# A causal mask in four row groups, and softmax reciprocals carried through HBM, in a fused attention and mixture-of-experts kernel

## The chip, the cores and the metric

The kernel runs on one core of a Trainium2 chip. The metric is device time in microseconds (us). The kernel before took 909.91 us, the median of 3 runs (909.03 to 910.14).

## The reference, cut to what matters

32 sequences of 256 tokens, width 128, float32. Attention has 8 heads in 2 groups that share keys and values of rank 32; then come a layer norm, a mixing layer, a second norm and 8 experts of which each token takes 2. The part that the change touches:

```python
scores = jnp.einsum('bqhrd,bkhd->bhrqk', q, k) * scale
causal = jnp.tril(jnp.ones((Tq, Tq), dtype=bool))
scores = jnp.where(causal, scores, jnp.finfo(scores.dtype).min)
probs = jax.nn.softmax(scores, axis=-1)
y = jnp.einsum('bhrqk,bkhd->bqhrd', probs, v)
```

## The kernel before

The program has two long stages. The attention stage (up to about 550 us) takes one sequence ("item") per step, 32 items, as a pipeline written out by hand: in step b the engines work on items b+2 (transposed input), b+1 (keys, queries, scores), b, b-1, b-2 (output projection, first norm), b-3 and b-4 (mixing, second norm, router). Each engine runs its own in-order program; semaphores join them, and Python only sets the order. `in_fours` writes the first and last steps out and puts those between in a loop of four steps.

In one step TensorE (PE) does, in this order: `scores` for group 1 of item b, two of its three `fill`s (transposes of the exponents' arguments, line 655), `keys` (696), `values` of item b-1 (670, 674), `recips_to_columns` (748), the third `fill`, `queries` (706), `x2_to_columns` (796), `centred_to_columns` (776), `sums_to_rows` (735), and then `scores` for group 0 of item b+1, three fills, `values` of item b, logits and v (718, 722), `mixed` (786), `x_to_columns` (686) and `project_out` (765). `scores` is three parts: four products of 256 columns (634), one for each head, each in its own group of 32 array rows; four of 128 columns (638) in the same way; and four bfloat16 products of the whole array (641) that add the mask, identity times a 128x256 mask. The four heads' scores lie in four PSUM banks, `X`.

The softmax is normalized late. `values` also sums the exponentials, so that rows 32r to 32r+31 of `ys[:, parity, g, 1]` all hold head r's sums (ScalarE copies them out of PSUM, `keep_values`, line 937). Before, PE turned them so that tokens lie on partitions (`sums_to_rows`), VectorE (DVE) took 128x16 reciprocals (`reciprocals`, 1073), GpSimd (POOL) spread each over 32 columns (`recb`, 549), PE transposed them back (`recips_to_columns`), and DVE multiplied (`latents`, 1080, into `ylT`). The chain of item b-1 begins in step b and ends in step b+1.

The other four PSUM banks go round as a ring. `RING` lists its 18 users in PE's order; each waits until the reader of the fourth entry before it has read.

DVE's order in a step: row maxima `maxes` (1054, 1055) and `subtract` (1064, 1066) of group 1, `latents`, a piece of the routing, `reciprocals`, `maxes` and `subtract` of group 0 of the next item, then `router` (1091), `second_norm` (1113), `first_norm` (1122). The DMA queue of SyncE (SP) issues in a step one load of `xq` and one of `xr`; at step 2 it also issues the experts' weights, 4.5 MB (lines 375 to 377).

Of the kernel before, what the change touches and what calls it, by code (L numbers as in the profile page):

```python
# [14 lines left out]
P = 128  # L15
# [65 lines left out]
def build(nc, x, wq, wk_down, wv_down, wk_up, wv_up, wo, g1, be1, mix_w, mix_b, g2, be2, router_w, w1, b1, w2, b2, out):  # L81
# [17 lines left out]
    y_d = nc.dram_tensor("y_scratch", [2 * TOKENS, D], F32).ap()  # L99
    y_t = y_d.rearrange("(k n t p) d -> n p k t d", k=2, n=NB // 2, p=P)  # L100

    with ExitStack() as ctx:
# [7 lines left out]
        def sem(name):  # L110
# [9 lines left out]
        mask_bf = sb("mask_bf", [P, 2, P], BF16)  # L120
# [7 lines left out]
        pick = sb("pick", [P, REP])  # L128
# [27 lines left out]

        wq_sb = sb("wq_sb", [P, HEADS, P], part=setup)
# [5 lines left out]
        diff = sb("diff", [P, GROUPS, REP, 3 * P], part=attention)  # L163
        xq = sb("xq", [P, 2, QT, D], part=attention)
# [6 lines left out]
        probsT = sb("probsT", [P, GROUPS, 3, REP, P], part=attention)  # L171
        ys = sb("ys", [P, 2, GROUPS, 2, T], part=attention)
        recips = sb("recips", [P, GROUPS, QT, REP], part=attention)
        recb = sb("recb", [P, GROUPS, QT, REP, LAT], part=attention)
# [88 lines left out]
                 "fill_done exp_done pv_done yl_read sums_done rec_done rec_spread rst_done yl_scaled wvo_done "  # L263
# [19 lines left out]
        sums_done, rec_done, rec_spread, rst_done = (S[n] for n in "sums_done rec_done rec_spread rst_done".split())  # L283
# [19 lines left out]
        SET_DVE = 13  # L303
        CONSTS = 24
        LAG = dict(before=2, after=8, first=3)

        RING = ("f0 f1 k pv rst f2 q x2t ct sums", "f0 f1 pv f2 v m1 xt wvo")
        RING = [(name, half) for half in range(2) for name in RING[half].split()]

        def readers(name, half, b):  # L310
# [3 lines left out]
            if name == "pv":  # L314
# [3 lines left out]
                "ct": (ct_read, -3, 1, 1), "sums": (rec_done, -1, 1, 1), "rst": (yl_scaled, -2, 1, 1),  # L318
# [9 lines left out]
        def ring(name, half, b):  # L328

            i = RING.index((name, half))  # L330
            return R[(i + 2 * b.parity) % 4]
# [18 lines left out]
        def _(sp):  # L350
# [79 lines left out]
        def _(pool):  # L430
# [8 lines left out]
            const(pool.memset(mask_bf[:], 0.0))  # L439
# [7 lines left out]
            const(pool.memset(pick[:], 0.0))  # L447
# [6 lines left out]
            pool.wait_ge(const_ready, 16)  # L454
# [3 lines left out]
            for n in range(2):  # L458
                const(pool.affine_select(out=mask_bf[:, n], in_=mask_bf[:, n], compare_op=ALU.is_ge, fill=MASKED,
                                         base=0, pattern=[[-1, P]], channel_multiplier=1))  # L460
            const(pool.affine_select(out=pick[:], in_=pick[:], compare_op=ALU.not_equal, fill=1.0,
                                     base=0, pattern=[[-LAT, REP]], channel_multiplier=1))
# [6 lines left out]
            pool.wait_ge(const_ready, 23)  # L469
            pool.tensor_copy(ident_bf[:], ident[:]).then_inc(const_ready, 1)  # L470
# [30 lines left out]
            def step(b):  # L501
# [43 lines left out]
                c = b.shift(-1)  # L545
                if c.exists():
                    wait(pool, rec_done, c.n(1, 1))
                    wait(pool, rst_done, c.n(1))
                    pool.tensor_copy(recb[:], recips[:].unsqueeze(4).broadcast_to([P, GROUPS, QT, REP, LAT])  # L549
                                     ).then_inc(rec_spread, 1)  # L550
# [35 lines left out]
        def _(pe):  # L586
# [28 lines left out]
            pe.wait_ge(set_dve, 8)  # L615
# [6 lines left out]
            def scores(c, g):  # L622
# [103 lines left out]
            def sums_to_rows(c, b):  # L726
                if not c.exists():
                    return
                o = ring("sums", 0, b)
                ring_free(pe, "sums", 0, b)  # L730
                wait(pe, yl_read, c.n(2, 2))
                for g in range(GROUPS):
                    for t in range(QT):
                        at = (g * QT + t) * REP
                        ins = mm(o[:, at:at + REP], ys[:, c.parity, g, 1, t * P:(t + 1) * P], pick[:],  # L735
                                 start=True, stop=True)
                ins.then_inc(sums_done, 1)

            def recips_to_columns(c, b):
                if not c.exists():  # L740
                    return
                o = ring("rst", 0, b)
                ring_free(pe, "rst", 0, b)
                wait(pe, rec_spread, c.n(1, 1))
                for g in range(GROUPS):
                    for t in range(QT):
                        at = g * T + t * P
                        ins = tr(o[:, at:at + P], recb[:, g, t].rearrange("p r l -> p (r l)"), ident[:])
                ins.then_inc(rst_done, 1)

# [60 lines left out]
            def step(b):  # L811
# [537 lines left out]
```

## Time and profile before

| | |
|---|---|
| profiled execution: its time, its span | 910.16 us, 908.4 us |
| PE busy | 759.9 us, 84% |
| DVE busy | 620.5 us, 68% |
| ACT (ScalarE) busy | 521.2 us, 57% |
| POOL busy | 510.4 us, 56% |
| granted TensorE clock, mean | 0.913 |

Each engine's busy time is that of its instructions; PE's ends are modelled, so PE is best read by the distance between the starts of two groups of its instructions. A wait is printed as the idle time ahead of an instruction and what ended it. In a timeline neighbouring instructions of one line are merged, and xN counts them. A float32 product stands in the trace as two passes, so four of them are x8.

### The profile page before, as it was taken

To read this page: it belongs to the slowest core of one execution; us is meant where nothing else is said; L and a number is where in the kernel's file an instruction comes from. 1 tells how busy PE (TensorE), PEld (TensorE's weight loads), DVE (VectorE), ACT (ScalarE), POOL (GpSimd) and SP (SyncE) were. 2 spreads that over 40 slices of the span, in tenths; PEclk is the share of its full clock that TensorE was granted. 3 is DMA by queue.
4 is the path that set the end of the run, shared out by engine and by line. 5 is a ranking of instruction groups with operands and counts; after the bars stand their busy time and mean duration, and the time that the engine had idled before them with its cause. 6 is when DMAs were issued, how large, how long until landed. Compare 5 with 4: busy or idle time off the path is not lost.

```text
span 908.4 us, 27697 instructions
## 1 busy us (share of the span) xinstructions
PE 759.9 (84%) x7873; PEld 671.1 (74%) x7874; DVE 620.5 (68%) x2207; ACT 521.2 (57%) x1295; POOL 510.4 (56%) x756
## 2 busy tenths in 40 slices
PE   5799999999999999999999760699999999993000
PEld 4677878888878888888887650699999999993000
DVE  1355588878787878787877457377777777674564
ACT  1466766666666666666666111566766667661433
POOL 1002435676767766677667777255555555555553
PEclk9999999999999999999999655799999999997555
DMA  4006000111110111111010002222222222222664
GB/s 122 19 14 233 13 25 19 46 36 43 32 42 29 41 32 38 37 34 43 28 32 28 27 25 92 64 78 78 67 79 73 79 70 71 71 76 75 173 175 138
DMA packets 79736, 56.76 MB, mean 62 GB/s; under 512 B 8386, under 2 KB 73257, under 8 KB 79672
## 3 DMA queue, kind: packets, MB, share of 16 engines
q1 hardware_dynamic: 70968, 38.90, 15.5%
q0 software_dynamic: 8704, 17.06, 5.6%
q8 instruction: 33, 0.54, 0.2%
q14 instruction: 31, 0.25, 0.1%
HBM read 32.53 MB, written 24.44 MB: 63 GB/s over the span
## 4 chain that ended last, share of the span: by engine, by line
PE 63%; DVE 10%; issue 9%; POOL 8%; ACT 5%; DMA 3%; SPq 1%; POOLq 0%; DVEq 0%; ACTq 0%
PE bank L875 14%; PE bank L655 6%; PE scores L864 4%; PE scores L863 4%; PE scores L865 4%; PE scores L634 4%; PE bank L670 3%; PE scores L641 3%; POOL queue_scratch L496 3%; PE bank L674 3%; PE bank L696 3%; PE bank L765 2%; PE bank L735 2%; PE bank L706 2%; DMA yv<-y_scratch 2%
## 5 line engine op out<-in xcount | busy, mean ns | idle before, releaser
L561 POOL DMA_INDIRECT y_scratch<-yb,dest x144 | 139.9, 971 | 120.5 <-DVE gate_b L1278 95.2
L911 ACT ACTIVATE probsT<-bank 128x512 f32<-128x512 f32 x192 | 110.0, 607 | 122.4 <-PE bank L655 121.9
L991 ACT ACTIVATE hT<-scores,b_cur 128x256 f32<-128x256 f32 x288 | 113.1, 475 | 76.3 <-PE scores L865 76.3
L875 PE MATMUL bank<-w_sb,hT 128*128 x1152 | 140.2, 275 | 0.0
L875 PEld LDWEIGHTS bank<-w_sb,hT 128*128 128x128 f32 x1152 | 134.2, 192 | 0.0
L655 PE MATMUL bank<-ident,diff 128*128 128x128 f32 x768 | 107.5, 277 | 0.0
L921 ACT ACTIVATE diff<-scores,negm 128x256 f32<-128x256 f32 (+1 forms) x256 | 86.9, 423 | 31.4 <-DVE negm L1055 31.1
L1054 DVE TENSOR_REDUCE negm<-scores 128x4 f32<-128x1024 f32 x64 | 77.7, 1213 | 30.9 <-PE scores L641 30.6
L655 PEld LDWEIGHTS bank<-ident,diff 128*128 128x128 f32 x768 | 87.2, 142 | 7.5 <-issue 6.5
L863 PE MATMUL scores<-zT_hi,w_cur 128*128 128x256 f32 x288 | 88.0, 305 | 0.0
L864 PE MATMUL scores<-zT_lo,w_cur 128*128 128x256 f32 x288 | 82.3, 286 | 0.0
L865 PE MATMUL scores<-zT_hi,w_cur 128*128 128x256 f32 x288 | 81.5, 283 | 0.0
L496 POOL DMA_INDIRECT queue_scratch<-rows_all,slots x64 | 65.5, 1024 | 22.0 <-issue 22.0
L496 POOL DMA_INDIRECT queue_scratch<-stage,slots x64 | 65.8, 1028 | 20.7 <-issue 20.7
L1284 DVE CAST w_cur<-w_sb 128x512 fp32r x72 | 33.6, 466 | 51.2 <-issue 34.8
L670 PE MATMUL bank<-probsT,v_sb 128*32 128x256 f32 (+1 forms) x1024 | 66.6, 332 | 1.0 <-DVE a_sb L1122 1.0
L674 PE MATMUL bank<-probsT,ones_col 128*32 128x256 f32 (+1 forms) x1024 | 65.1, 326 | 0.0
L512 POOL TENSOR_TENSOR cen<-a_sb,mv 128x256 f32<-128x256 f32 x32 | 19.5, 610 | 79.9 <-DVE mv L1102 72.5
L1010 ACT ACTIVATE o_sb<-acc,nb,r 128x128 f32<-128x128 f32 x64 | 26.3, 482 | 56.7 <-POOL nb L580 56.7
L864 PEld LDWEIGHTS scores<-zT_lo,w_cur 128*128 128x128 f32 x288 | 55.8, 194 | 0.0
L865 PEld LDWEIGHTS scores<-zT_hi,w_cur 128*128 128x128 f32 x288 | 55.6, 193 | 0.0
L549 POOL COPY recb<-recips 128x512 f32<-128x512 f32 x32 | 20.1, 628 | 63.2 <-DVE recips L1073 63.2
(203 smaller groups left out, 1872.9 us busy)
## 6 DMA issues: line engine op xcount, KB each, us to landing
xb<-queue_scratch SPq DMA_DIRECT2D x72, 132.0 KB, 2.2
yv<-y_scratch SPq DMA_DIRECT2D x32, 256.0 KB, 3.2
xq<-in_L_attn_x SPq DMA_DIRECT2D x32, 128.0 KB, 2.4
xr<-in_L_attn_x SPq DMA_DIRECT2D x32, 128.0 KB, 2.1
out<-o_sb SPq DMA_DIRECT2D x16, 256.0 KB, 2.4
y_scratch<-yb,dest POOLq DMA_INDIRECT x144
queue_scratch<-pad_rows SPq DMA_DIRECT2D x16, 132.0 KB, 2.8
w_sb<-in_L_ffn_w SPq DMA_DIRECT2D x1, 2048.0 KB, 8.5
```

Of the source, the lines that this page charges most:

```text
L496: pool.indirect_dma_start(out=queue_d, out_offset=bass.IndirectOffsetOnAxis(ap=slots[:, q.parity, k, t:t + 1], axis=0), in_=row, in_offset ...
L561: pool.indirect_dma_start(out=y_d, out_offset=bass.IndirectOffsetOnAxis(ap=dest[:, p, m:m + 1], axis=0), in_=yb[:, p, m, :], in_offset=Non ...
L655: ins = tr(o[:, r * P:(r + 1) * P], diff[:, g, r, at:at + P], ident[:])
L670: mm(o[LAT * r:LAT * (r + 1), at:T], v_sb[:, p, n, g, :], pt, start=first, stop=not first, skip_group_check=True)
L674: ins = mm(o[LAT * r:LAT * (r + 1), T + at:2 * T], ones_col[:], pt, start=False, stop=not first, skip_group_check=True)
L863: mm(o, hi, zT_hi[:, p], start=True, stop=False)
L864: mm(o, hi, zT_lo[:, p], start=False, stop=False)
L865: ins = mm(o, lo, zT_hi[:, p], start=False, stop=True)
L875: ins = mm(bank[4 + p][:, m * P:(m + 1) * P], hT[:, p, f, m * P:(m + 1) * P], w2_sb[:, bass.ds(e, 1), f, :].rearrange("p e d -> p (e d)"), ...
L911: nc.scalar.activation(probsT[:, g, f].rearrange("p r k -> p (r k)"), ring(f"f{f}", g, c)[:], ACT.Exp).then_inc(exp_done, 1)
L921: ins = nc.scalar.activation(diff[:, g, r, at:at + n], X[:, r, at:at + n], ACT.Identity, bias=negm[:, g, t, r:r + 1])
L991: nc.scalar.activation(hT[:, p, f, :], bank[2 * p + f // 2][:, (f % 2) * BLOCK:(f % 2 + 1) * BLOCK], ACT.Silu, bias=b1_cur[:, p, f:f + 1]) ...
```

## The change

Two parts. The mask is added in 16 small products a group instead of 4 large ones: the 32 rows of row group r hold a part of the mask for 32 of the 128 columns (`mask_bf[lat, i]`, 32x128, is the stationary operand) and a 32x64 selection matrix moves (`chunk_bf`); chunk i is added for all four heads, each in its own row group and PSUM bank. `s_done` now counts each of the last four products. The mask's table is made at the start by four DVE instructions out of `ahead`, and `chunk_bf` by eight copies of POOL.

The reciprocals go by DMA. SP stores the sums of 4 partitions into HBM (8 KB), loads them back as 128x16, and after DVE's reciprocal stores them (128 rows of 64 bytes) and loads each head's 2 KB back 32 times, in four DMAs. PE's `sums_to_rows` and `recips_to_columns` and POOL's `recb` are gone, and two users leave the ring. DVE's `reciprocals` moves behind `subtract` of the next item.

```diff
+                c = i.shift(-1)
+                if c.exists():
+                    wait_apart(sp, yl_read, c.n(2, 2), S["apart_sp"])
+                    sp.dma_start(sums_d, ys[0:P:LAT, c.parity, :, 1, :]).then_inc(sums_out, 16)
+                    wait_apart(sp, sums_out, c.n(16, 16), S["apart_sp"])
+                    sp.dma_start(sums[:], sums_d.rearrange("r g t -> (r g t)").rearrange("(p s) -> p s", p=P)
+                                 ).then_inc(sums_in, 16)
+                    wait_apart(sp, rec_done, c.n(1, 1), S["apart_sp"])
+                    sp.dma_start(recips_d.rearrange("r g t -> (r g t)").rearrange("(p s) -> p s", p=P), recips[:]
+                                 ).then_inc(rec_out, 16)
+                    wait_apart(sp, rec_out, c.n(16, 16), S["apart_sp"])
+                    wait_apart(sp, yl_scaled, c.n(1), S["apart_sp"])
+                    for r in range(REP):
+                        sp.dma_start(rec_bc[LAT * r:LAT * (r + 1)], recips_d[r].partition_broadcast(LAT)
+                                     ).then_inc(rec_in, 16)
...
-        RING = ("f0 f1 k pv rst f2 q x2t ct sums", "f0 f1 pv f2 v m1 xt wvo")
+        RING = ("f0 f1 k pv f2 q x2t ct", "f0 f1 pv f2 v m1 xt wvo")
...
-                for r in range(REP):
-                    ins = mm(X[:, r, P:T + P], ident_bf[:], mask_bf[:].rearrange("p n k -> p (n k)"),
-                             start=False, stop=True, skip_group_check=True)
-                ins.then_inc(s_done, 1)
+                for i in range(REP):
+                    for r in range(REP):
+                        lat = slice(LAT * r, LAT * (r + 1))
+                        o = X[:, r, P:T + P].rearrange("p (n k) -> p n k", n=2)[:, :, LAT * i:LAT * (i + 1)]
+                        ins = mm(o, mask_bf[lat, i], chunk_bf[lat], start=False, stop=i == REP - 1,
+                                 skip_group_check=True)
+                        if i == REP - 1:
+                            ins.then_inc(s_done, 1)
...
+            for r in range(REP):
+                rows = slice(LAT * r, LAT * (r + 1))
+                link(v.tensor_scalar(mask_bf[rows], ahead[rows], float(-LAT * r), MASKED, ALU.is_lt, ALU.mult))
...
-                recips_to_columns(b.shift(-2), b)
...
-                sums_to_rows(b.shift(-1), b)
...
-                reciprocals(b.shift(-1), b)
 
                 maxes(b.shift(1), 0)
                 subtract(b.shift(1), 0)
+                reciprocals(b.shift(-1))
```

PE between `values` of item b-1 and the next `scores`, before:

```order
202 L674 MATMUL bank<-probsT,ones_col 32x128 x4
203 L748 MATMUL bank<-ident,recb 128x128 [waits rec_spread,exp_done]
204 L748 MATMUL bank<-ident,recb 128x128 x3
205 L655 MATMUL bank<-ident,diff 128x128 [waits exp_done]
206 L655 MATMUL bank<-ident,diff 128x128 x3
207 L706 MATMUL bank<-xT,absq 128x256 [waits k_read]
208 L706 MATMUL bank<-xT,absq 128x256
209 L796 MATMUL bank<-ident,x 128x128 [waits b_dve,yl_read]
210 L796 MATMUL bank<-ident,x 128x128
211 L776 MATMUL bank<-ident,cen 128x128 [waits a_pool,yl_scaled]
212 L776 MATMUL bank<-ident,cen 128x128
213 L735 MATMUL bank<-pick,ys 128x4 [waits yl_read,exp_done]
```

The same place in the changed kernel, up to the mask (its line 655 is the mask, 670 the fills, 721 `queries`, 786 and 766 the two transposes, 645 and 649 the scores):

```order
193 L689 MATMUL bank<-probsT,ones_col 32x128 x4
194 L670 MATMUL bank<-ident,diff 128x128 [waits exp_done]
195 L670 MATMUL bank<-ident,diff 128x128 x3
196 L721 MATMUL bank<-xT,absq 128x256 [waits exp_done]
197 L721 MATMUL bank<-xT,absq 128x256
198 L786 MATMUL bank<-ident,x 128x128 [waits b_dve,k_read]
199 L786 MATMUL bank<-ident,x 128x128
200 L766 MATMUL bank<-ident,cen 128x128 [waits a_pool,yl_read]
201 L766 MATMUL bank<-ident,cen 128x128
202 L645 MATMUL scores<-k_sb,q_sb 128x256 [waits k_read,q_read,sub_dve,sub_act]
...
204 L649 MATMUL scores<-k_sb,q_sb 128x128 x4
205 L655 MATMUL scores<-chunk_bf,mask_bf 128x2x32 x16
```

The two turns of the reciprocals are gone, and the wait for ScalarE's copy of `ys` (`yl_read`) has moved from `x2_to_columns` to `centred_to_columns`.

SP's queue around step 2 in the changed kernel, from the reciprocals of one item over the weights to those of the next:

```order
31 L381 DMA recips_scratch<-recips 128x16 [waits rec_done]
32 L386 DMA rec_bc<-recips_scratch 32x512 [waits rec_out,yl_scaled]
33 L386 DMA rec_bc<-recips_scratch 32x512 x3
34 L391 DMA xr<-in_L_attn_x 128x2x128 [waits a_dve]
35 L394 DMA w_sb<-in_L_ffn_w 128x8x512
36 L395 DMA w_sb<-in_L_ffn_w 128x32x128
37 L396 DMA b_bc<-in_L_ffn_b 128x1024
38 L372 DMA xq<-in_L_attn_x 128x2x128 [waits xt_done]
39 L376 DMA sums_scratch<-ys 8x1x256 [waits yl_read]
40 L378 DMA sums<-sums_scratch 128x16 [waits sums_out]
41 L381 DMA recips_scratch<-recips 128x16 [waits rec_done]
```

Seven small DMAs of each item now stand in the one queue that also carries `xq`, `xr` and, once, the weights.

## Rows read from the trace of the kernel before

**Rows 1.** The page: busy time, share of the span and instructions of each engine

```profile
PE 759.9 (84%) x7873; PEld 671.1 (74%) x7874; DVE 620.5 (68%) x2207; ACT 521.2 (57%) x1295; POOL 510.4 (56%) x756
```

**Rows 2.** Busy time by engine in one stretch, then granted clock, DMA share, GB/s

```profile
159.65:486.49 326.84, 324.78 (x3849) 268.95 (x3848) 263.89 (x837) 216.03 (x538) 230.27 (x361) 1.00 0.12 36
```

**Rows 3.** PE in order of time (start, us, engine, line): four starts of scores

```profile
56.29 0.71 PE L634 MATMUL scores<-k_sb,q_sb 32*128 32x256 f32 x8
...
159.65 0.71 PE L634 MATMUL scores<-k_sb,q_sb 32*128 32x256 f32 x8
...
174.19 0.71 PE L634 MATMUL scores<-k_sb,q_sb 32*128 32x256 f32 x8
...
486.49 0.71 PE L634 MATMUL scores<-k_sb,q_sb 32*128 32x256 f32 x8
```

**Rows 4.** PE in order of time, pieces of one step

```profile
312.35 0.66 PE L748 MATMUL bank<-ident,recb 128*128 128x128 f32 x4
312.85 0.60 PE L655 MATMUL bank<-ident,diff 128*128 128x128 f32 x4
...
314.58 0.95 PE L735 MATMUL bank<-pick,ys 128*128 128x4 f32 x8
315.47 0.71 PE L634 MATMUL scores<-k_sb,q_sb 32*128 32x256 f32 x8
316.00 0.40 PE L638 MATMUL scores<-k_sb,q_sb 32*128 32x128 f32 x8
316.34 0.61 PE L641 MATMUL scores<-mask_bf,ident_bf 128*128 128x256 bf16 x4
316.79 1.04 PE L655 MATMUL bank<-ident,diff 128*128 128x128 f32 x8
```

**Rows 5.** Waits of DVE, 159 to 486 us: us in total, times, longest

```profile
DVE logits L1091 <- ACT v_sb L931: 33.4, 22, 1.6
...
DVE negm L1054 <- PE scores L641: 1.6, 3, 0.5
```

**Rows 6.** DVE in order of time, one step and the start of the next

```profile
325.88 1.21 DVE L1054 TENSOR_REDUCE negm<-scores 128x4 f32<-128x1024 f32 x1
...
332.57 0.25 DVE L1073 RECIPROCAL recips<-bank 128x16 f32<-128x16 f32 x1
...
335.28 0.41 DVE L1066 TENSOR_TENSOR diff<-scores,negm 128x256 f32<-128x256 f32 x1
337.30 0.36 DVE L1091 SCALAR_TENSOR_TENSOR logits<-bank,r,rb 128x8 f32<-128x8 f32 x2 [1.60 <-ACT v_sb L931]
...
340.66 1.23 DVE L1054 TENSOR_REDUCE negm<-scores 128x4 f32<-128x1024 f32 x1
...
343.54 0.68 DVE L1080 TENSOR_TENSOR ylT<-bank,ys 128x512 f32<-128x512 f32 x1
```

**Rows 7.** ACT in order of time: the sums' copy in that step

```profile
329.07 0.60 ACT L937 COPY ys<-bank 128x512 f32<-128x512 f32 x1
```

**Rows 8.** POOL in order of time: its last work for DVE's second norm

```profile
334.57 0.73 POOL L542 TENSOR_TENSOR x1c<-x,c 128x256 f32<-128x256 f32 x1 [0.18 <-POOL x L539]
```

**Rows 9.** DMA issues: times, KB each, median us from issue to landing

```profile
xr<-in_L_attn_x SPq DMA_DIRECT2D x32, 128.0 KB, 2.1
...
queue_scratch<-pad_rows SPq DMA_DIRECT2D x16, 132.0 KB, 2.8
...
b_bc<-in_L_ffn_b SPq DMA_DIRECT2D x1, 512.0 KB, 14.2
```

**Rows 10.** SP's issues in order of time: a small one, and the last of the weights

```profile
1.68 0.42 SPq L353 DMA_DIRECT2D up_sb<-in_L_attn_wv_up  x1
...
73.32 9.54 SPq L377 DMA_DIRECT2D b_bc<-in_L_ffn_b  x1
```

**Rows 11.** DVE in order of time: one row of the step with the weights

```profile
82.49 0.41 DVE L1066 TENSOR_TENSOR diff<-scores,negm 128x256 f32<-128x256 f32 x1
```

**Rows 12.** DVE in order of time, set-up

```profile
13.26 0.42 DVE L1040 TENSOR_SCALAR absq<-bank 128x256 f32<-128x256 f32 x1 [1.07 <-PE bank L605]
```

More of the change, by code:

```diff
@@ L155, in build @@
         absq = sb("absq", [P, HEADS, LAT])
+        ahead = sb("ahead", [P, REP, P], part=setup)
         wq_sb = sb("wq_sb", [P, HEADS, P], part=setup)
@@ L163, in build @@
         diff = sb("diff", [P, GROUPS, REP, 3 * P], part=attention)
+        probsT = sb("probsT", [P, GROUPS, 3, REP, P], part=attention)
         xq = sb("xq", [P, 2, QT, D], part=attention)
@@ L170, in build @@
         negm = sb("negm", [P, GROUPS, QT, REP], part=attention)
-        probsT = sb("probsT", [P, GROUPS, 3, REP, P], part=attention)
         ys = sb("ys", [P, 2, GROUPS, 2, T], part=attention)
-        recips = sb("recips", [P, GROUPS, QT, REP], part=attention)
-        recb = sb("recb", [P, GROUPS, QT, REP, LAT], part=attention)
+        sums = sb("sums", [P, REP * GROUPS * T // P], part=attention)
+        recips = sb("recips", [P, REP * GROUPS * T // P], part=attention)
+        rec_bc = sb("rec_bc", [P, GROUPS, T], part=attention)
         ylT = sb("ylT", [P, GROUPS, T], part=attention)
@@ L438, in _ @@
             const(pool.memset(ident[:], 0.0))
-            const(pool.memset(mask_bf[:], 0.0))
+            ramp(ahead[:], [[-LAT, REP], [1, P]], by_row=-1)
             const(pool.memset(half_neg[:], -0.5))
@@ L453, in _ @@
             const(pool.memset(rows_all[:, :, D:], 0.0))
-            pool.wait_ge(const_ready, 16)
+            pool.wait_ge(const_ready, 15)
             const(pool.affine_select(out=ident[:], in_=ident[:], compare_op=ALU.not_equal, fill=1.0,
                                      base=0, pattern=[[-1, P]], channel_multiplier=1))
[L458 to L462, printed above, removed]
             const(pool.affine_select(out=earlier[:], in_=earlier[:], compare_op=ALU.is_ge, fill=0.0,
@@ L468, in _ @@
             ramp(rows_all[:, :, D], [[P, TILES]], by_row=1)
-            pool.wait_ge(const_ready, 23)
-            pool.tensor_copy(ident_bf[:], ident[:]).then_inc(const_ready, 1)
+            pool.wait_ge(const_ready, 19)
+            const(pool.tensor_copy(ident_bf[:], ident[:]))
+            pool.wait_ge(const_ready, 20)
+            for i in range(REP):
+                rows = slice(LAT * i, LAT * (i + 1))
+                for n in range(2):
+                    const(pool.tensor_copy(chunk_bf[rows, n], ident_bf[rows, rows]))
             def wait(eng, sem, value):
@@ L544, in step @@
                 enqueue(q, range(2, 5) if even else range(6, 8))
[L545 to L550, printed above, removed]
             in_fours(pool, NB, step, **LAG)
@@ L639, in scores @@
                        skip_group_check=True)
[L640 to L643 removed]
+                for i in range(REP):
+                    for r in range(REP):
[5 more added lines that the diff above has]
+                            ins.then_inc(s_done, 1)
             def fill(c, g, f):
@@ L724, in values_and_logits @@
                     ins.then_inc(v_done, 1)
[L726 to L749, printed above, removed]
             def project_out(c, q, b):
@@ L1051, in maxes @@
                     return
-                wait(dve, s_done, c.n(2, g + 1))
+                wait(dve, s_done, c.n(8, 4 * g + 4))
                 wait(dve, sub_act, c.n(2, g))
@@ L1067, in subtract, with reciprocals, latents @@
                                 negm[:, g, 0, 0:n].unsqueeze(2).broadcast_to([P, n, P]), ALU.add).then_inc(sub_dve, 1)
[L1069 removed]
+            def reciprocals(c):
                 if c.exists():
[L1071 to L1076 removed]
+                    wait(dve, sums_in, c.n(16, 16))
+                    wait(dve, rec_out, c.n(16))
+                    v.reciprocal(recips[:], sums[:]).then_inc(rec_done, 1)
+            def latents(c):
                 if c.exists():
[L1078 removed]
+                    wait(dve, rec_in, c.n(64, 64))
                     wait(dve, wvo_done, c.n(1))
[L1080 to L1081 removed]
+                    v.tensor_tensor(ylT[:], rec_bc[:], ys[:, c.parity, :, 0], ALU.mult).then_inc(yl_scaled, 1)
             def router(c, b):
@@ L1203, in step @@
                 subtract(b, 1)
-                latents(b.shift(-2), b)
+                latents(b.shift(-2))
                 if even:
```

34 lines of the change are left out of this document (13 added, 21 removed).

## The prediction

> **What bounds the kernel now.** The page comes first [rows 1]: PE is the busiest engine at 84% of the span, DVE has 68%, so no engine is full over the whole. The busy time by stretches splits it. From 159.65 to 486.49 us, in the attention stage, PE is busy 324.78 of 326.84 us at the full clock of 2.4 GHz, DVE 263.89, POOL 230.27, ACT 216.03 [rows 2]. So PE is the bound there, and the change touches only this stage and the set-up; the experts' stage behind it should merely start earlier.
>
> Next, PE in order of time gives the step. The second `scores` of a step starts at 56.29 us first and at 486.49 us last, 29 steps later: 430.20 / 29 = 14.83 us a step. A quiet step, from 159.65 to 174.19, takes 14.54 us [rows 3]. The 0.29 us between the two is what the engines lose to each other now and then.
>
> Last, how far behind is the next engine? The waits of DVE in the same stretch hold one regular entry: `router` waits for ScalarE's copy of v, 33.4 us in 22 times, 1.52 us each. For scores it waited 3 times, 1.6 us in all [rows 5]: whenever PE has scores ready, DVE is still at earlier work. One step of DVE shows the same, 325.88 to 340.66 with one wait of 1.60, so 13.18 us of its own [rows 6]. Over the stretch DVE needs 14.83 - 1.52 = 13.3 us a step. PE is the bound by no more than 1.5 us; take more than that from it and DVE is the bound.
>
> **What the change takes from PE.** `sums_to_rows` takes from 314.58 to the next start at 315.47, 0.89 us; `recips_to_columns` from 312.35 to 312.85, 0.50 us [rows 4]. Together 1.39 us a step; the quiet step would be 13.15 us.
>
> **The mask.** Four whole-array products take 316.34 to 316.79, 0.45 us, twice a step. The new ones are 16 of 64 columns. The nearest row is the 128-column scores in the same row groups: 8 passes, 316.00 to 316.34, 0.34 us [rows 4]. If the number of passes decides, 16 take 0.68; if the columns decide, 16 x 64 is as much as 8 x 128, and they take 0.34. I take 0.45, no change, between the two as the count doubles while the columns of one halve; the ends are -0.22 and +0.46 us a step. Up to +0.15 DVE hides it. If the loads of the four row groups did not overlap at all, each pass would cost what a whole-array float32 pass costs, 0.89 / 8 = 0.11 us, and 16 of them 1.78 us: 2.7 us more a step (rival 3).
>
> A rule of the Trainium skill speaks for that: in TensorE: Matmul & The Clock Gate, section LDWEIGHTS, a weight load takes its column count over 1.2 in ns whatever its rows, so 107 ns for each of the 16. Its section on row and column tiling lets loads of different row groups overlap. The trace sides with the overlap, with 8 loads and 8 products in 0.34 us [rows 4]. By the first alone the mask would take an estimated 1.7 us.
>
> **DVE.** `latents` and `reciprocals` stay, with one operand from SBUF instead of PSUM; 0.68 and 0.25 us [rows 6], taken as unchanged. The bound is then DVE at 13.3 us, with PE at 13.15 close behind. I add 0.25 us for what they lose to each other, about what the step has over the quiet one now: 13.55 us. Gain 14.83 - 13.55 = 1.28 us, times 29 = 37.1 us.
>
> POOL loses `recb`. Its work for the second norm ends at 335.30 [rows 8]; DVE would ask for it at about 337.30 + 0.36 - 1.60 = 336.0, so 0.7 us of cover is left, and nothing is charged. ScalarE's copy of `ys` ends at 329.67 [rows 7], and `centred_to_columns`, which now waits for it, would come up about 0.7 us ahead of it in such a step. The scores behind it are still ready before DVE wants them; also nothing.
>
> **The reciprocals' way.** The sums' copy ends at 329.67; DVE asks for the loaded sums behind `subtract`, at 335.28 + 0.41 = 335.69: 6.0 us of cover. The way is two transfers and three hand-overs. A 128 KB load lands 2.1 us after its issue, a 132 KB store into HBM 2.8 [rows 9]; these are 8 KB. With 2.1 each and 0.15 a hand-over it is 4.7, with 2.8 each 6.1. It fits.
>
> The second half is tight. The reciprocals end at 335.69 + 0.25 = 335.94; `latents` would start at 343.54 - 1.60 = 341.94 (the idle time is gone) [rows 6]: 6.0 us of cover. The way: hand-over 0.15, store 2.1, hand-over 0.15, three issues of 0.42 ahead of the fourth load [rows 10], that load 2.1, hand-over 0.15: 5.9 us. With the store at 2.8 and the load at 2.8 it is 7.3. From below, small transfers may land sooner than any row shows; that gains nothing. I take 5.9, no wait. Each microsecond over 6.0 stops DVE by that much in each of 29 steps, and behind the waiting `latents` stand the routing, the maxima of the next item, and so PE's fills.
>
> The Trainium skill (DMA: Bandwidth & Descriptors, the anatomy of one DMA) gives about 2.0 us of fixed cost for a small DMA; by it the way would be an estimated 5.7 us. The same page (Specifications) asks for at least 512 bytes a descriptor and says that below it the engine reads, modifies and writes; the reciprocals are stored in rows of 64 bytes. That speaks for rival 1.
>
> **The weights, once.** SP needs 9.54 us, from 73.32 to 82.86, to issue the last of the weights, and it lands 14.2 us after its start, at 87.5 [rows 9, 10]. In the changed kernel the sums of item 2 are the next but one in this queue. They can't land before about 87.8, the load back not before 90.2. DVE asks for them behind `subtract`, at 82.90 now [rows 11], 81.5 with the shorter step: late by 8.7 us. Some 1.5 us of the next step is idle in DVE anyway, so +7 us, once. If nothing of the small transfers queues behind the weights, it is 0 to 2.
>
> **Set-up.** Four more DVE instructions of 32x512 elements ahead of `absq`. 128x256 takes 0.42 us, 128x512 takes 0.68 [rows 6, 12]: 1.7 to 2.7 us, less the 1.07 us that DVE waits there now: +0.6 to +1.6. POOL's eight copies are hidden behind the weights' arrival. I take +1.3.
>
> **Sum.** 910.16 (the profiled execution's own time) - 37.1 + 7 + 1.3 = 881.4 us. That execution lies 0.25 above the median, so 881 us.
>
> **The rivals.** About 0.2% is what a measurement of this kernel can tell from no change.
>
> 1. The way of the reciprocals is longer than its cover, and `latents` waits in each step. Place: DVE's line 1080 of now. At 7.3 us it waits 1.3 of which the 0.25 of slack takes part: a step of about 14.6 us, 910.16 - 29 x 0.23 + 8.3 = 911.8 us. Break-even is a step of 14.54, which is a way of 7.1 us or so; beyond it the kernel is slower. For it: 64-byte rows, four loads in a row, the 2.8 us row. Against: sizes under a tenth of those in the rows. Somewhere between (6.3 to 7.1 us) it gives 887 to 908.
> 2. Less is lost than I charge: the step falls to DVE's 13.3 and the small transfers slip past the weights. 910.16 - 29 x 1.53 + 1.3 + 1 = 868 us. For it: each transfer has most of the way as cover. Against: SP's issue of 9.54 us comes first in order, whatever the transfers do.
> 3. Weight loads do not overlap in the mask: PE's step is 13.15 + 2.7 = 15.85 us, 910.16 + 29 x 1.02 + 8.3 = 948 us. Against it stands the 0.34 us of 8 passes. At 0.68 us for the mask instead, PE needs 13.6 and the step is about 13.85: 890 us.
>
> **Chances.** Forecast, with the mask at either of its near ends (872 to 893): 0.55. Rival 1 in part (893 to 908): 0.17; in full, slower or equal: 0.10. Rival 2: 0.14. Rival 3 in full: 0.04. The range 867 to 904 leaves out rival 3, the upper half of rival 1 and a little below rival 2, about 0.2. Faster by over 0.2%: 0.85; within 0.2%: 0.03; slower: 0.12.
>
> **What would show it.** In the changed kernel's profile: 29 steps between the same two starts of scores, at 13.4 to 13.7 us; DVE's regular wait for v gone or under 0.4 us; mask to first fill 0.35 to 0.55 us; no regular wait of `latents` for a DMA; one long wait of `reciprocals` for `sums` near 80 us, and none later; the first transpose of x about 1.3 us later. A wait of `latents` in every step, a PE that waits for DVE's `subtract` for a microsecond or more, or a mask of over 0.7 us would make the forecast wrong.

## The result, and the profile after

The changed kernel takes 912.84 us (median of 19 runs, 909.97 to 915.17) against 910.12 for the one before (19 runs). The ratio is 1.0028, with a 95% interval of 1.0019 to 1.0037: slower by 0.3%, where 881 us was forecast. The profiled execution has a span of 912.4 us, 4.0 more than before.

The page of the changed kernel, busy time by engine, and its two DMA queues that carry instructions (packets, MB, share):

```profile
PE 713.6 (78%) x8257; PEld 620.2 (68%) x8258; DVE 621.8 (68%) x2211; ACT 519.1 (57%) x1295; POOL 498.2 (55%) x728
...
q8 instruction: 35, 0.57, 0.3%
q14 instruction: 33, 0.26, 0.1%
```

PE's busy time fell by 46 us [rows 1] and the kernel is no faster. The same stretch as [rows 2] in the changed kernel, then four microseconds in the middle of it:

```profile
159.65:486.49 326.84, 295.51 (x4123) 235.16 (x4123) 266.46 (x837) 215.77 (x543) 220.12 (x340) 0.99 0.20 56
...
333.50:337.50 4.00, 4.00 (x56) 2.90 (x55) 3.71 (x10) 2.35 (x7) 3.29 (x6) 0.57 0.07 19
```

PE is idle there for 31 of 327 us, where it was idle for 2. And its granted clock, 1.00 all through that stretch before, averages 0.57 over the four microseconds: most of them ran at 1.2 GHz.

PE in order of time, the second `scores` of a step at five points of the changed kernel (line 645 there):

```profile
55.48 0.71 PE L645 MATMUL scores<-k_sb,q_sb 32*128 32x256 f32 x8
...
105.18 0.71 PE L645 MATMUL scores<-k_sb,q_sb 32*128 32x256 f32 x8
...
203.94 0.71 PE L645 MATMUL scores<-k_sb,q_sb 32*128 32x256 f32 x8
...
430.72 0.71 PE L645 MATMUL scores<-k_sb,q_sb 32*128 32x256 f32 x8
...
488.19 0.71 PE L645 MATMUL scores<-k_sb,q_sb 32*128 32x256 f32 x8
```

The three middle points in the kernel before (the ends are in [rows 3]; the window cuts these rows after four passes):

```profile
99.91 0.50 PE L634 MATMUL scores<-k_sb,q_sb 32*128 32x256 f32 x4
...
203.34 0.50 PE L634 MATMUL scores<-k_sb,q_sb 32*128 32x256 f32 x4
...
427.66 0.50 PE L634 MATMUL scores<-k_sb,q_sb 32*128 32x256 f32 x4
```

| stretch | before | after | difference |
|---|---|---|---|
| up to the first point | 56.29 | 55.48 | -0.8 |
| 3 steps, one with the weights | 43.62 | 49.70 | +6.1 |
| 7 written-out steps | 103.43 | 98.76 | -4.7 (0.67 a step) |
| 15 steps of the loop | 224.32 | 226.78 | +2.5 (0.16 a step) |
| 4 written-out steps | 58.83 | 57.47 | -1.4 |
| all behind | 421.9 | 424.2 | +2.3 |

PE was 1.39 us a step lighter, and more, and the loop's steps got none of it. The written-out steps got part of it. In the first of them DVE has no routing to do and waits for PE's scores, as here in the changed kernel, so PE is the bound there:

```profile
113.46 1.23 DVE L1045 TENSOR_REDUCE negm<-scores 128x4 f32<-128x1024 f32 x1 [2.83 <-PE scores L655]
```

In the five steps before the loop (138.96 to 209.45 us by the starts of DVE's `ylT`) DVE needs 12.8 us a step apart from its wait for v, in the fifteen of the loop (to 436.01) 13.7.

What lies behind the attention stage is the same code in every kernel of this study but for what it waits for of the weights, and took 418.8 to 425.3 us in the fifteen profiled executions (421.9 in the first kernel below, which is the changed one but for its weights). The 2.3 us of the last line are within that, and nothing shows that the change causes them.

**The waits.** Changed kernel, 159.65 to 486.49 us (total, times, longest):

```profile
DVE logits L1080 <- ACT v_sb L919: 30.9, 22, 2.4
ACT diff L909 <- DVE negm L1046: 30.3, 43, 1.6
...
PE scores L645 <- ACT q_sb L919: 21.4, 22, 1.2
```

DVE's wait for v, 33.4 us before [rows 5], is still there, and PE has a regular wait that it did not have: `scores` for the copy of q, 1 us a step. No `ylT` and no `recips` stands in the list. Now one step, first ScalarE in order of time, then DVE and PE of the same kernel:

```profile
321.15 1.36 ACT L909 ACTIVATE diff<-scores,negm 128x256 f32<-128x256 f32 x4 [0.87 <-DVE negm L1046]
322.38 0.60 ACT L925 COPY ys<-bank 128x512 f32<-128x512 f32 x1
322.85 0.64 ACT L899 ACTIVATE probsT<-bank 128x512 f32<-128x512 f32 x1
323.34 0.30 ACT L919 COPY v_sb<-bank 128x128 f32<-128x128 f32 x1
```

```profile
319.31 1.21 DVE L1045 TENSOR_REDUCE negm<-scores 128x4 f32<-128x1024 f32 x1
320.44 0.68 DVE L1046 TENSOR_REDUCE negm<-scores 128x4 f32<-128x512 f32 x1
...
322.18 0.24 DVE L1064 RECIPROCAL recips<-sums 128x16 f32<-128x16 f32 x1
323.76 0.36 DVE L1080 SCALAR_TENSOR_TENSOR logits<-bank,r,rb 128x8 f32<-128x8 f32 x2 [1.34 <-ACT v_sb L919]
```

```profile
318.25 0.32 PE L655 MATMUL scores<-chunk_bf,mask_bf 32*128 32x64 bf16 x16
318.50 1.09 PE L670 MATMUL bank<-ident,diff 128*128 128x128 f32 x8
...
321.83 0.64 PE L737 MATMUL bank<-wkv_sb,xT 128*128 128x64 f32 x4
322.30 0.66 PE L776 MATMUL bank<-m,cenT 128*128 128x128 f32 x4
...
333.22 0.71 PE L645 MATMUL scores<-k_sb,q_sb 32*128 32x256 f32 x8 [0.95 <-ACT q_sb L919]
...
334.24 1.97 PE L670 MATMUL bank<-ident,diff 128*128 128x128 f32 x8
```

Read backwards from DVE's `logits` at 323.76: it waits for the copy of v at 323.34. That copy is behind an exponential, the copy of `ys` and the four subtractions in ScalarE's own order, and the subtractions began at 321.15, when DVE's second maximum was done. PE had v ready at about 322.4 and has no part in it. So DVE waits for ScalarE, which waits for DVE: 4.45 us from DVE's maximum to its router, whatever PE does. The last row is the half clock: eight passes in 1.97 us that took 1.09 at 318.50.

**The weights.** SP's issues in order of time, then DVE's, changed kernel:

```profile
73.01 11.34 SPq L396 DMA_DIRECT2D b_bc<-in_L_ffn_b  x1
84.39 0.43 SPq L372 DMA_DIRECT2D xq<-in_L_attn_x  x1
84.95 0.56 SPq L376 DMA_DIRECT2D sums_scratch<-ys  x1
88.94 0.34 SPq L378 DMA_DIRECT2D sums<-sums_scratch  x1
...
322.52 0.34 SPq L381 DMA_DIRECT2D recips_scratch<-recips  x1
324.09 1.71 SPq L386 DMA_DIRECT2D rec_bc<-recips_scratch  x4
```

```profile
90.63 0.25 DVE L1064 RECIPROCAL recips<-sums 128x16 f32<-128x16 f32 x1 [10.74 <-DMA sums<-sums_scratch]
...
330.79 0.68 DVE L1070 TENSOR_TENSOR ylT<-rec_bc,ys 128x512 f32<-128x512 f32 x1
```

The sums of item 2 lie behind the weights as foreseen. In a common step the reciprocals are stored and the store is waited for within 1.57 us (322.52 to 324.09), and `ylT` at 330.79 waits for nothing.

### The profile page after: what moved, and what is told of

It reads as the page before. It is cut to its first block, busy times and chain, and to the rows that moved or that the text cites. A ratio compares the mean times of both kernels' runs of the same rounds, so it can differ in the third digit from the quotient of the medians.

```text
span 912.4 us, 28775 instructions
## 1 busy us (share of the span) xinstructions
PE 713.6 (78%) x8257; PEld 620.2 (68%) x8258; DVE 621.8 (68%) x2211; ACT 519.1 (57%) x1295; POOL 498.2 (55%) x728
## 4 chain that ended last, share of the span: by engine, by line
PE 39%; DVE 20%; issue 17%; ACT 9%; POOL 7%; DMA 4%; SPq 2%; DVEq 1%; POOLq 0%; ACTq 0%
PE bank L863 13%; PE scores L851 4%; PE scores L852 4%; PE scores L853 4%; DVE negm L1046 3%; PE bank L670 3%; ACT diff L909 3%; POOL queue_scratch L513 2%; DVE st L1088 2%; DMA yv<-y_scratch 2%; PE scores L645 2%; PE bank L839 2%; PE bank L685 2%; ACT ys L925 2%; DVE x L1102 1%
## 5 line engine op out<-in xcount | busy, mean ns | idle before, releaser
L670 PE MATMUL bank<-ident,diff 128*128 128x128 f32 x768 | 115.9, 289 | 7.5 <-DVE x L1102 7.4
L670 PEld LDWEIGHTS bank<-ident,diff 128*128 128x128 f32 x768 | 84.9, 145 | 24.1 <-issue 12.7
L645 PE MATMUL scores<-k_sb,q_sb 32*128 32x256 f32 x512 | 47.1, 436 | 33.3 <-ACT q_sb L919 31.2
```

Source lines behind the costliest of these rows:

```text
L670: ins = tr(o[:, r * P:(r + 1) * P], diff[:, g, r, at:at + P], ident[:])
```

## The experiments

Medians are device time. The runs of the kernel before beside them had medians of 909.4 to 910.5 us; ratios are to those. The theory from here on: (1) the step is held by the loop of DVE and ScalarE, so PE's time is worth little; (2) the weights cost some 8 us; and, from the second group on, (3) PE's new idle time brings stretches at 1.2 GHz. The rival is that of the prediction, that DVE's wait for v was PE's slack.

### The weights in eight steps

```diff
-                if isinstance(i.group, int) and i.off == 2:
+                if isinstance(i.group, int) and 2 <= i.off < 2 + EXPERTS:
+                    e = i.off - 2
+                    sp.dma_start(w1_sb[:, e], w1[e]).then_inc(w_in[3], 16)
...
```

> The changed kernel, with the experts' weights (4.5 MB) loaded expert by expert in eight steps instead of at once in step 2. Theory A: the one wait of reciprocals for sums (10.74 us) comes from these loads, which hold SP and the rings; it falls under 2 us, the step there goes from 22.8 us (two starts of scores) to about 14, and the kernel takes 904 to 906 us. Rival: the first use of the way through HBM is slow by itself; then the wait stays and the time stays at 913.

902.8 us, ratio 0.991 (0.989 to 0.994). The same three steps take 40.3 us in place of 49.7: the weights cost 9.4 us, where the forecast had 7. This version is the base of most that follow.

### Queries early; the router late; all three

```diff
-        RING = ("f0 f1 k pv f2 q x2t ct", ...
+        RING = ("f0 f1 k q pv f2 x2t ct", ...
...
                 keys(b.shift(1), b)
+                queries(b.shift(1), b)
...
-                router(b.shift(-4), b)
                 second_norm(b.shift(-3), b)
                 first_norm(b.shift(-2), b)
+                router(b.shift(-4), b)
```

The first two hunks are queries early (q's copy on ScalarE moves with them), the last is the router late.

> The changed kernel with queries right behind keys on TensorE, and ScalarE's copy of q right behind that of k, so that scores no longer wait for q_sb behind ScalarE's subtract, ys and exp. Theory A: the steps are set by a loop of VectorE and ScalarE (maxima, subtract, ys, exp, copy of v, router), and PE's wait for q_sb only shows that PE is idle; the wait goes, the step falls by 0 to 0.4 us, 901 to 913 us. Rival B: the wait for q_sb is the bound; about 1.0 us less in each of 29 steps, 884 us.

> The changed kernel with VectorE's router behind first_norm, so that its wait for ScalarE's copy of v (1.3 us a step) is covered by the norms; GpSimd then waits for the router before it overwrites r2. Theory A: this opens the loop of VectorE and ScalarE, and the next longest loop (maxima, subtract, ys, exp, q_sb, scores, scores) of 13.4 to 13.9 us is left: 0.5 to 1.0 us a step, 884 to 900 us. Rival B: the wait for v was slack; the wait moves to the maxima or to PE, and the time stays at 912 to 914.

> The changed kernel with all three edits: weights in eight parts, q early, router late. Theory A: both loops are open, the step falls to VectorE's own 13.3 to 13.6 us: 905 less 26 x 1.2, 868 to 880 us. Rival B (only the clock's falls and the HBM traffic cost the gain): 900 to 905, as with the weights alone.

Queries early: 910.53 us, ratio 1.000 (0.999 to 1.002). Router late: 917.04 us, 1.007 (1.004 to 1.009). All three: 913.37 us, 1.004 (1.002 to 1.005), where 868 to 880 was expected. The router late was above everything expected of it too (884 to 900, or 912 to 914). Each wait went where it was sent and came back under another name. PE's waits with queries early, then a wait of DVE with the router late:

```profile
PE bank L701 <- ACT ys L925: 22.4, 16, 1.9
```

```profile
DVE x L1103 <- PE bank L777: 27.1, 22, 1.5
```

With the router late, DVE waits for the mixing layer instead, which PE makes right behind v, and PE's next fill, whose bank is that of v and the logits, has to wait for the router. With queries early the attention stage holds 11 stretches at 1.2 GHz behind 100 us, and steps of up to 16.7 us with them; the mean clock of the program is 0.887 in both kernels with it, and was 0.908 in the changed one. That gave theory (3). It can't be the amount of idle time alone, though: with the router late PE idles still more, 43 of 327 us, and the clock stays at 1.00:

```profile
159.65:486.49 326.84, 284.31 (x4104) 231.81 (x4094) 267.18 (x835) 213.74 (x538) 218.02 (x338) 1.00 0.20 55
```

### One part of the change alone

The kernel before with the row-group mask alone, and the changed kernel with the whole-array mask of before, which is the reciprocals' way alone:

> The kernel before with the row-group mask alone; the reciprocals stay on TensorE. Theory C (the step is held by the loop of VectorE's maxima, ScalarE's subtraction and copies, and TensorE's next scores, and idle TensorE time brings stretches at 1.2 GHz): the mask takes 0.25 instead of 0.45 us, 0.4 us a step; as TensorE is still the busiest here, about a half of it comes back: 900 to 907 us, with none or one stretch at the half clock in the attention stage. The theory of the prediction (TensorE is the bound by 1.5 us): all of it comes back, 29 x 0.4 = 12 us, 898 us. Rival (the whole loss lies with the mask): 911 us or more.

> The changed kernel with the whole-array mask of before: the reciprocals' way alone. It pays the weights' 8 us. Theory C: TensorE has 0.4 us a step more to do than in the changed kernel, all of it in time in which it waited for q or the sums' copy, and fewer stretches at the half clock: 909 to 914 us, no slower than the changed kernel beyond 2 us. If TensorE's work were what sets the step, it is 12 us slower than the changed kernel, 924 us.

The mask alone: 921.26 us, ratio 1.010 (1.008 to 1.013). The reciprocals alone: 916.03 us, 1.005 (1.004 to 1.007). Both are worse than the two together. The reciprocals alone are 3 us above the changed kernel, where at most 2 was expected, and 12 if PE's time set the step. The mask alone lies where its rival had it (911 or more, the whole loss with the mask), but not for the rival's reason. Its trace holds three idle times of PE like this one, one at each turn of the loop of four steps, and its page an instruction queue twice as long:

```profile
326.79 1.24 PE L638 MATMUL scores<-k_sb,q_sb 32*128 32x256 f32 x8 [3.13 <-issue]
```

```profile
q8 instruction: 64, 1.05, 0.5%
```

"issue" says that nothing that the profile shows was waited for. 64 packets, in place of 33 in the kernel before and 35 in the changed one, are some 30 times 16 KB more, ten a turn. PE's loop has 663 instructions in this program, 624 in the changed kernel and 567 before. Each of the three idle times (2.65 to 3.13 us) is followed by a stretch at half clock.

### A longer loop, and half of the small products

The first adds PE products that nobody reads, 12 of them tiny, so that the loop has 684 instructions (its base is the kernel of the next section, with 640). The second is the kernel before with the row-group mask for group 0 alone (615).

```diff
+                    for _ in range(12):
+                        mm(X[:, 0, T + P:T + P + 32], ident_bf[:], ident_bf[:, 0:32], start=True, stop=True,
+                           skip_group_check=True)
```

> The kernel with the added products ahead of the scores (898.4 us), with three of the four large ones and twelve very small ones, which together take no longer: TensorE's loop of four steps has 684 instructions in place of 640. In the mask-only kernel it has 663, and TensorE stood still for 2.65 to 3.1 us at each of the loop's three turns with nothing to wait for. Theory: that is the length of the loop; it does so here too, with the half clock behind it: three stalls of 2.7 us or more, 905 to 916 us. Rival (the stall belongs to something else in the mask-only kernel): 897 to 901 us, no idle time of over 0.5 us at the turns.

> The kernel before with the row-group mask for group 0 alone and the whole-array mask for group 1. TensorE's loop of four steps has 615 instructions, where before has 567, the mask-only kernel 663 (it stood still at each turn) and the kernel with the added products 640 (it did not). Theory: no stall at the turns, so the mask, worth 0.2 us a step here, gives what it did in the written-out steps and nothing in the loop: 906 to 911 us. If a mask in row groups costs time of its own, apart from the loop's length: 913 us or more.

911.04 us for the longer loop, where its base takes 898.4; and 911.43 us, ratio 1.002 (1.001 to 1.003), for half of the small products, 0.4 above what was expected. The longer loop stands still three times (2.68 to 2.96 us), its instruction queue has 64 packets, and the half clock follows each time. One of its stalls:

```profile
254.49 1.24 PE L650 MATMUL scores<-k_sb,q_sb 32*128 32x256 f32 x8 [2.93 <-issue]
```

The loop with half of the products has 35 packets and no stall, and its attention stage is 0.6 us shorter than before. So it is the loop's length, somewhere between 640 and 663 of these instructions, that costs some 4 us a turn, and not the small products: the changed kernel has as many of them, and no stall. The Trainium skill (Advanced Engine Details and Errata, ISA Cache) gives an instruction cache of 128 KB on TensorE, in lines of 16 KB; the packets of 16 KB agree with it. That the loop is fetched again at each turn because it no longer fits is argued from these packets. That half of the products leaves the kernel 0.2% slower lies behind the attention stage in its profiled execution (425.3 us, the longest of the fifteen); its cause stays open.

### PE kept busy while it waits

Four float32 products of 128 columns ahead of the wait for k and q, into columns of PSUM that nobody reads; the weights in eight steps:

```diff
+                if g == 0:
+                    for _ in range(4):
+                        mm(X[:, 0, T + P:2 * T], ident[:], ident[:], start=True, stop=True, skip_group_check=True)
```

> The changed kernel with the weights loaded in eight steps, and four float32 products of 128 columns more a step ahead of the scores of group 0, between the waits for the free PSUM banks and the waits for k and q. Their result is never read. They take about 1 us of TensorE, in the time in which it waited 0.95 us for q. Theory C: the four stretches at the half clock between 250 and 390 us go away, each of which costs 1.7 to 2 us, and the step is otherwise as before: 893 to 899 us, faster than without the added work (902.8). If the half clock has another cause, or costs nothing on the path, 902 to 906 us. If TensorE's time counts in full, 29 us more: 930 us.

898.44 us, ratio 0.985 (0.982 to 0.988): useless work makes the kernel 4.4 us faster. The clock, over seven microseconds of the kernel without the products, then over the attention stage of the kernel with them:

```profile
261.00:268.00 7.00, 6.25 (x83) 4.78 (x84) 4.89 (x15) 4.86 (x13) 5.83 (x9) 0.76 0.09 23
```

```profile
159.65:475.90 316.25, 305.14 (x4162) 245.73 (x4161) 258.91 (x809) 208.19 (x524) 212.81 (x329) 1.00 0.21 57
```

Four stretches at 1.2 GHz are gone, each of which had made its step 1.2 to 1.4 us longer than the same step here. The changed kernel has two in its loop; against the same steps here they are worth 2.2 of its +2.5 us. The steps that had none are as long as before (15.14 us without the products and 15.14 with them, for instance): PE's time itself is worth nothing in this order.

This kernel also tells how long the loop's step is at full clock, and how long DVE waits for v in these fifteen steps:

```profile
193.14:418.50 225.36, 215.60 (x2927) 172.43 (x2926) 184.09 (x573) 146.09 (x368) 149.54 (x233) 1.00 0.20 55
```

```profile
DVE logits L1082 <- ACT v_sb L921: 19.8, 15, 1.5
```

That is 15.02 us a step, 1.32 of them the wait; without it 13.70 would be left.

### The order of the copies

What DVE waits for comes earlier on PE and ScalarE: v, the logits and the mixing layer directly behind the second fill of group 1, v's copy ahead of ScalarE's subtraction, the output projection ahead of the transposes of x. The first run has this alone, the second has queries early too, both with the weights in eight steps:

```diff
-        RING = (..., "f0 f1 pv f2 v m1 xt wvo")
+        RING = (..., "f0 f1 v m1 pv f2 wvo xt")
...
+                values_and_logits(b.shift(1), b.shift(-4), b)
+                mixed(b.shift(-3), b)
                 values(b, 0, b)
                 fill(b, 1, 2)
-                values_and_logits(b.shift(1), b.shift(-4), b)
-                mixed(b.shift(-3), b)
...
                 exps(b, 1, 1)
+                move(c, v_read, b, "v", 1, ...)
                 subtract(b.shift(1), 0)
```

> The changed kernel with the weights in eight steps and the second half of the step alone in the new order (v, the logits and the mixing layer behind the second fill, v copied ahead of ScalarE's subtraction); queries and the copy of q stay late. It tells which wait held the step. Theory (the loop is VectorE's maxima, ScalarE's subtraction and the copies behind it, and VectorE's router behind the copy of v): the router's wait goes, the waits for q and for the sums' copy stay at 1 us each, in part off the path: a step of 14.0 to 14.4, 878 to 890 us. If the copy of q was the half that mattered: 897 to 903 us.

> The changed kernel with the weights in eight steps, and what VectorE and TensorE wait for done earlier on TensorE and ScalarE: queries and the copy of q right behind keys and k; v, the logits and the mixing layer right behind the second fill of group 1, v copied ahead of ScalarE's subtraction, and the output projection ahead of the transposes of x. Theory C, first half (the order of ScalarE's copies holds the step): VectorE's wait for v is under 0.3 us, and the step falls to 13.5 to 14.0 us where the clock is full; second half: the stretches at 1.2 GHz become more, ten or so, and give back 1.7 us each: 880 to 897 us. If the waits only move, as with the router placed late: 903 to 912 us.

869.55 us, ratio 0.954 (0.951 to 0.956), and 865.47 us, 0.949 (0.947 to 0.951). Both are better than expected, by 9 and 15 us, and neither has a stretch at 1.2 GHz in the steps, where ten were expected of the second. That one is the fastest kernel of this study, 45 us under the one before. Its DVE in order of time, then its fifteen steps of the loop:

```profile
317.23 0.24 DVE L1064 RECIPROCAL recips<-sums 128x16 f32<-128x16 f32 x1
317.39 0.27 DVE L1080 SCALAR_TENSOR_TENSOR logits<-bank,r,rb 128x8 f32<-128x8 f32 x2
317.57 0.60 DVE L1102 SCALAR_TENSOR_TENSOR x<-bank,rs,x1c 128x128 f32<-128x128 f32 x2
```

```profile
181.60:387.91 206.31, 194.57 (x2808) 158.67 (x2807) 181.40 (x573) 147.25 (x368) 150.84 (x234) 1.00 0.22 60
```

`logits` follows `recips` without a wait, and the step is 206.31 / 15 = 13.75 us where it was 15.1. The same fifteen steps of the first of the two kernels, which has the late queries:

```profile
187.61:393.24 205.63, 193.11 (x2808) 158.56 (x2807) 180.11 (x573) 149.82 (x368) 150.21 (x233) 1.00 0.22 60
```

They take 13.71 us each: of the 15.02 above exactly the wait is gone. PE still waits a little (12 us in 206), and the clock stays at 1.00. PE's wait for q, 15.3 us in 20 times in the first of the two kernels, costs it 4 us against the second, and these come in the first steps: that wait was visible and nearly free. The wait for v was the one that counted. Which of the moves in that edit opened it, the copy of v on ScalarE or the products on PE, no run tells; in the step shown above v was ready on PE about 0.9 us before ScalarE came to it.

### The order without the change, and with half of it

> The kernel before with the new order of both halves, and neither the mask in row groups nor the reciprocals through HBM. Theory: TensorE has some 14.5 us of work a step there and was idle for 1.9 us in 224, so the order can give only what the step has over that, 0.3 us: 900 to 909 us. If the order alone makes the gain of 45 us, whatever TensorE has to do: 865 to 880 us.

> The kernel of 865.5 us (new order, weights in eight steps, reciprocals through HBM) with the whole-array mask of before: what the mask in row groups is worth where VectorE is the bound. Theory: TensorE has 0.4 us a step more to do and is idle for 0.8 us a step now, so 864 to 869 us. If TensorE's time still counts, 29 x 0.4 = 12 us more, 877 us.

The kernel before in the new order: 916.65 us, ratio 1.007 (1.004 to 1.009), slower, where 900 to 909 was expected. DVE no longer waits for v there, but for PE:

```profile
DVE ylT L1080 <- PE bank L748: 31.3, 21, 1.8
```

The loop's fifteen steps take 234.18 us there, 15.6 each in place of 14.95, and PE is idle for 8 of them, where it was for 2. So this run shows that the order alone gives nothing, and not that PE's work was the only thing in its way: the reciprocals' turn on PE, which the changed kernel does not have, became a wait of its own.

The kernel of 865.5 us with the old mask: 880.03 us, ratio 0.965 (0.963 to 0.968), 14.6 us slower, where 0 to 3 was expected. I had read 0.8 us a step of idle PE time as cover again. It is not: 0.4 us more of PE makes each step 0.34 us longer in the loop (211.43 against 206.31 in fifteen), and 0.38 over all 29 steps (402.28 against 391.17). That PE and DVE wait for each other in turn is the likely reason, and no run isolates it. In the new order PE's time is worth nearly its full price. In the old one, the added products of the section above took about 1 us of it a step and cost nothing.

## Why the prediction was wrong

**What bounds the kernel: the step that failed.** "Over the stretch DVE needs 14.83 - 1.52 = 13.3 us a step. PE is the bound by no more than 1.5 us." DVE's 13.3 us was about right: with the wait gone, the step is 13.7. But the wait of 1.52 us was taken for slack that PE leaves, and it belonged to a loop that PE is not in: DVE's maximum, ScalarE's subtraction, two operations more, the copy of v, DVE's router. The prediction took the wait off the step; it belonged to the sum. The kernel before had two bounds of nearly the same length, PE's work at 14.5 and this loop at 14.8, and the change moved only the first. The rows that would have told it stood in the trace of the kernel before, ahead of the router at 337.30 [rows 6]:

```profile
332.74 1.21 DVE L1054 TENSOR_REDUCE negm<-scores 128x4 f32<-128x1024 f32 x1
...
334.58 1.36 ACT L921 ACTIVATE diff<-scores,negm 128x256 f32<-128x256 f32 x4 [0.34 <-DVE negm L1055]
...
336.77 0.30 ACT L931 COPY v_sb<-bank 128x128 f32<-128x128 f32 x1
```

ScalarE, for whose copy DVE waits, had itself waited for DVE's maximum: 4.56 us from maximum to router, 4.45 in the changed kernel. That this loop set the step is shown by the second half's new order, 902.8 to 869.6 us with the same work on each engine: the loop's step at full clock fell from 15.02 to 13.71 us, by the 1.32 of the wait. In the written-out steps the bound was PE, or nearly: there the change gave 0.67 us a step.

**What PE gives up**: right. The two turns are gone, and 46 us of busy time with them.

**The mask**: 318.25 to 318.50, 0.25 us in place of 0.45, cheaper than both of my ends (0.34 and 0.68). Its operands are bfloat16 and the row I took as nearest is float32 in two passes; 16 products of 64 columns are not priced by it. The forecast would have been lower yet. Rival 3 is out: the weight loads of four row groups overlap. By the rule of the Trainium skill on one load (TensorE: Matmul & The Clock Gate, LDWEIGHTS) alone it would have been an estimated 1.7 us; its section on row and column tiling, by which loads of different row groups overlap, is the one that the trace bears out.

**The clock**: not in the prediction. The trace of before shows no half clock between 34 and 505 us, and PE was idle for 2 us in 327 there; I did not ask what idle time would bring. The two stretches cost 2.2 us. What brings them is not settled by the amount of idle time, as the run with the router late had more of it and none of them.

**The reciprocals' way**: no regular wait, rival 1 out. In the changed kernel that is partly luck: the cover was 8.4 us (322.42 to 330.79), as the wait for v stayed, and not the 6.0 of the prediction. The fastest kernel puts it to the test: the reciprocals end there at 317.47, and `ylT` follows 6.2 us later. Its row, and DVE's waits for this load from 100 to 430 us:

```profile
323.65 0.68 DVE L1070 TENSOR_TENSOR ylT<-rec_bc,ys 128x512 f32<-128x512 f32 x1
```

```profile
DVE ylT L1070 <- DMA rec_bc<-recips_scratch: 1.8, 5, 0.6
```

So the way takes about the 5.9 us of the prediction, and fits with hardly anything to spare.

Store and hand-over took 1.57 us, where the prediction had 2.1 and 0.15; for the sums they took 1.81 (316.06 to 317.87), and 2.23 in the step before. The Trainium skill (DMA: Bandwidth & Descriptors, Anatomy of one DMA) gives 2.0 us of fixed cost for DMAs that GpSimd issues; those here, issued by SyncE, took about that or less, and the rows of 64 bytes brought nothing that can be seen.

**The weights**: 9.4 us in place of 7. The place and the mechanism were right (DVE waited 10.74 us, 8.7 was foreseen). SP's last issue took 11.34 us instead of 9.54, and PE came out of the wait at half clock (four passes of `keys` took 1.91 us at 92.29, and 1.03 at 326.54).

**Set-up**: the four instructions cost 1.78 us on DVE, but the first transpose of x starts at 16.92 us, where it started at 16.66: +0.3, not +1.3.

**The loop's length**: not in the prediction, and by luck no cost to this change: the two turns that left PE's loop made room for the mask's 96 products more a turn. The mask alone would have paid it.

**Sum.** The profiled execution took 914.2 us, 32.8 more than the 881.4 forecast. The loop's 15 steps became 0.16 us longer instead of 1.28 shorter: 21.7 us, 2.2 of them the clock. The 14 written-out steps gave 9.3 us instead of 17.9: 8.6. The weights add 2.4 and what lies behind the attention stage 2.3, which other executions show too, up or down; set-up and the first steps take off 2.1.

## What to carry to other kernels

A wait of the second-busiest engine is slack of the busiest only if it waits for that one. Follow it back, in order of time, until it comes to PE or round to the waiting engine itself; if it comes round, that loop is a bound of its own, and its length is own work plus wait. Then shorten the loop first (here by the place of v's copy and of the products around it), and the busiest engine with it: the order alone gave 916.6 us, the lighter PE with the weights in eight steps 902.8, all together 865. And before small products are put in the place of large ones in a loop, look at the instruction queue of the page: in both loops that stood still at each turn it had 64 packets, in those that did not 31 to 36.

## What the runs showed of the hardware

- With PE idle for about 2 us in some 15 us steps, stretches at 1.2 GHz appeared in the middle of the loop, each worth 1.0 to 1.4 us of a step. About 1 us of products that nobody reads removed all four (902.8 to 898.4 us). The amount of idle time did not decide it: with the router late PE was idle for 43 of 327 us and the granted clock stayed at 1.00, and in the new order for 12 of 206 with the same.
- PE loops of 663 and 684 instructions in this program stood still for 2.65 to 3.13 us at each turn, with 64 packets of 16 KB on the instruction queue in place of 31 to 36; one of 640 did not. With the half clock behind it a turn costs about 4 us (12.6 us for three, 898.4 to 911.0).
- 16 bfloat16 products of 64 columns in four row groups take 0.25 us (318.25 to 318.50), loads included: 16 ns each.
- A store of 8 KB in rows of 64 bytes could be waited for and followed by the next issue 1.57 us after its own (322.52 to 324.09; 1.77 in the step behind).
